# Expert rows from transposes of h2T, and a ring of four output buffers, in an RWKV and mixture-of-experts layer

**Profile.** The page is one execution under the profiler, slowest core; times in us unless marked ns, Lnnn a source line. Parts: engine busy times, 40 slices in busy tenths (PEclk is TensorE's granted clock), DMA queues, the critical chain, the costliest instruction groups (busy, mean ns, idle before and its releaser), DMA issues. The chain is left out here.

```text
span 931.1 us, 18531 instructions
## 1 busy us (share of the span) xinstructions
PE 738.3 (79%) x4769; PEld 603.1 (65%) x4769; DVE 654.9 (70%) x2593; ACT 351.8 (38%) x825; POOL 591.1 (63%) x884
## 2 busy tenths in 40 slices
PE   3879989887988888988889641599999999888700
PEld 1456777566766765776667631499999998878600
DVE  1888998898888879888989645255555554344368
ACT  2433444533543454345343221244444443333200
POOL 5334668877887787788778667255555554544644
PEclk9999999999999999999999655699999999999955
DMA  5894000000000000000000001476777775655299
GB/s 139 332 415 164 1 10 19 22 14 20 15 21 12 24 16 15 17 19 21 15 19 22 18 28 56 159 226 225 227 230 229 229 226 182 205 178 163 91 262 278
DMA packets 68965, 106.23 MB, mean 114 GB/s; under 512 B 9655, under 2 KB 52499, under 8 KB 67888
## 3 DMA queue, kind: packets, MB, share of 16 engines
q1 hardware_dynamic: 51824, 84.42, 28.2%
q0 software_dynamic: 8640, 17.06, 5.4%
q10 hardware_dynamic: 8448, 4.20, 1.5%
HBM read 65.07 MB, written 41.49 MB: 114 GB/s over the span
## 5 line engine op out<-in xcount | busy, mean ns | idle before, releaser
L656 ACT ACTIVATE hid<-bank,wts 128x256 f32<-128x256 f32 x284 | 118.4, 471 | 186.8 <-PE bank L865 185.6
L535 POOL DMA_INDIRECT back<-yo,dest x142 | 139.6, 983 | 58.3 <-issue 57.3
L523 POOL DMA_INDIRECT sent<-pay,slot x128 | 135.7, 1060 | 35.8 <-issue 33.1
L865 PE MATMUL bank<-gotT,wts 128*128 128x256 f32 x568 | 139.1, 389 | 13.2 <-DVE gotT L1179 12.8
L754 PEld LDWEIGHTS scores<-R,K 128*128 128x128 f32 x896 | 118.2, 202 | 45.9 <-issue 28.9
L754 PE MATMUL scores<-R,K 128*128 128x128 f32 x896 | 132.1, 294 | 19.0 <-issue 10.8
L875 PEld LDWEIGHTS bank<-wts,hid 128*128 128x128 f32 x1136 | 138.6, 193 | 3.8
L875 PE MATMUL bank<-wts,hid 128*128 128x128 f32 x1136 | 138.8, 276 | 0.0
L865 PEld LDWEIGHTS bank<-gotT,wts 128*128 128x128 f32 x568 | 104.5, 194 | 28.0 <-issue 13.3
L480 POOL TENSOR_TENSOR K<-K,total 128x256 f32<-128x256 f32 x96 | 73.6, 767 | 53.1 <-PE scores L754 52.9
L1016 DVE TENSOR_TENSOR R<-R,total 64x256 f32<-64x256 f32 x192 | 85.9, 447 | 18.1 <-PE scores L754 16.5
(11 more groups left out here) (198 smaller groups left out, 1504.4 us busy)
## 6 DMA issues: line engine op xcount, KB each, us to landing
wts<-in_ffn_w_dram SPq DMA_DIRECT2D x71, 578.0 KB, 4.3
sent<-hid SPq DMA_DIRECT2D x8, 1320.0 KB, 18.8
got<-sent SPq DMA_DIRECT2D x71, 132.0 KB
back<-hid SPq DMA_DIRECT2D x8, 1024.0 KB, 19.5
hid<-back SPq DMA_DIRECT2D x32, 256.0 KB, 4.0
x_all<-in_attn_query_dram SPq DMA_DIRECT2D x16, 256.0 KB, 2.7
out_dram<-x_all ACTq DMA_DIRECT2D x16, 256.0 KB, 3.9
back<-yo,dest POOLq DMA_INDIRECT x142
```

The costliest lines, as they stand in the source:

```text
L523: g.indirect_dma_start(out=sent[:, :], out_offset=bass.IndirectOffsetOnAxis(ap=slot[:, q, k:k + 1], axis=0), in_=pay[:, q, k // TOPK, :], ...
L535: g.indirect_dma_start(out=back[:, :], out_offset=bass.IndirectOffsetOnAxis(ap=dest[:, i, j:j + 1], axis=0), in_=yo[:, i % 2, j, :], in_of ...
L656: a.activation(hid[:, i % 2, f, 0:BLK], bank[2 * (i % 2) + h][:, (f % 2) * BLK:(f % 2 + 1) * BLK], ACT.Gelu_apprx_tanh, bias=wts[:, i, B1_ ...
L865: last = m.matmul(bank[2 * (i % 2) + h][:, (f % 2) * BLK:(f % 2 + 1) * BLK], wts[:, i, f * P:(f + 1) * P], gotT[:, i % 2, 0:BLK], start=Tr ...
```

**Timings so far.**

- median of 3 runs: 925.3 us
- profiled execution, its own time: 933.17 us
- span of the profile: 931.1 us
- busy PE / DVE / POOL / ACT: 79% / 70% / 63% / 38%
- attention stage, experts stage, end: about 0 to 565, 590 to 872, 872 to 931 us

**Reference program.**

```python
mod = (silu(c) @ wmod).reshape(8, 6, 1, 128)
sa, ca, ga, sb, cb, gb = (mod[:, i] for i in range(6))
ga = (2 * (ga >= 0) - 1) * maximum(abs(ga), 0.25)        # gb likewise
h = layernorm(x) * (1 + ca) + sa
x = x + ga * attention(h)      # token shift, LoRA mixes, WKV6 recurrence (2 heads of 64), group norm, W_o
h = layernorm(x) * (1 + cb) + sb
# ffn(h): top-2 of 8 experts, 128 -> 512 -> 128, capacity 1.25
logits = h @ wr.T
vals, idx = top_k(logits, 2);  gating = softmax(of the two)
xg = h[dispatch]                                          # rows of h for each expert, in order of arrival
y = (gelu(xg @ w1 + b1) @ w2 + b2) * gate
x = x + gb * segment_sum(y, dispatch)
```

**Modification.** The rows for the experts are no longer made by POOL. PE transposes `h2T` back to token-major into B5, and ACT copies B5 into `pay`. The turn of `yn` and its copy out move from slot 10 to slot 11. `mod_rows` keeps only the two gate rows. In the experts stage the computed rows go through four buffers instead of two, and the destinations are computed in float into `dest_f` and converted into `dest` when the buffer is free.

```diff
-        mod_rows = sb("mod_rows", [P, B, 4, C])
+        mod_rows = sb("mod_rows", [P, B, 2, C])
+        dest_f = sb("dest_f", [P, 4, BJ])
+        rows_out = yo[:, :, :, :].rearrange("p a (b j) c -> p (a b) j c", j=BJ)
-        outs = [sem(f"outs{i}") for i in range(2)]
+        outs = [sem(f"outs{i}") for i in range(4)]
 # POOL, rear
-                if slot_no == 6:
-                    until(pool, scat[q], 16 * SUB * TOPK * b)
-                    pool.wait_ge(S["xn2_ready"], r + 1)
-                    ...
-                    take_wait(pool, 2)
-                    g.tensor_tensor(scaled[:, :, :], xn2[:, :, :],
-                                    mod_rows[:, bass.ds(b, 1), CB_R, :].to_broadcast([P, SUB, C]), ALU.mult).then_inc(S["pay_scaled"], 1)
-                if slot_no == 8:
-                    pool.wait_ge(S["pay_scaled"], r + 1)
-                    take_wait(pool, 3)
-                    g.tensor_tensor(pay[:, q, :, 0:C], scaled[:, :, :],
-                                    mod_rows[:, bass.ds(b, 1), SB_R, :].to_broadcast([P, SUB, C]), ALU.add).then_inc(S["pay_ready"], 1)
 # POOL, send_back
-                                         in_=yo[:, i % 2, j, :], in_offset=None,
-                                         bounds_check=TOPK * TOK - 1, oob_is_err=False).then_inc(outs[i % 2], 16)
+                                         in_=rows_out[:, i, j, :], in_offset=None,
+                                         bounds_check=TOPK * TOK - 1, oob_is_err=False).then_inc(outs[i], 16)
 # ACT, row copies at the start; tail; rear
-                        a.activation(mod_rows[:, i, :, :]..., (B5, B7)[i % 2], ACT.Copy).then_inc(S["rows_sb"], 1)
+                        a.activation(mod_rows[:, i, :, :]..., (B5, B7)[i % 2][:, 0:2 * C], ACT.Copy).then_inc(S["rows_sb"], 1)
-                if slot_no == 10:
+                if slot_no == 11:
                     act.wait_ge(S["ynT_ready"], t + 1)
                     a.activation(ynT[:, :], B5, ACT.Identity, bias=vecs[:, LNB:LNB + 1], scale=vecs[:, LNW:LNW + 1])...
                 if slot_no == 6:
                     act.wait_ge(S["ln2_rstd"], r + 1)
-                    until(act, S["pay_scaled"], r)
+                if slot_no == 10:
+                    until(act, scat[q], 16 * SUB * TOPK * b)
+                    act.wait_ge(S["h2_ready"], r + 1)
+                    a.activation(pay[:, q, :, 0:C], B5.rearrange("p (j c) -> p j c", c=C), ACT.Copy).then_inc(S["pay_ready"], 1)
 # PE, row matmuls at the start; tail; rear
-                        m.matmul((B5, B7)[i % 2], silu_rep[:, i, :], wmod_s[:, 2 * C:6 * C], start=True, stop=True).then_inc(S["rows_mm"], 1)
+                        m.matmul((B5, B7)[i % 2][:, 0:C], silu_rep[:, i, :], wmod_s[:, 2 * C:3 * C], start=True, stop=True)
+                        m.matmul((B5, B7)[i % 2][:, C:2 * C], silu_rep[:, i, :], wmod_s[:, 5 * C:6 * C], start=True, stop=True).then_inc(S["rows_mm"], 1)
-                if slot_no == 10:
-                    until(pe, S["route_step"], ROUTE_STEPS * (t - 1) + 1)
+                if slot_no == 11:
+                    until(pe, S["pay_ready"], t)
                     pe.wait_ge(S["yn_ready"], t + 1)
                     turn(B5, yn[:, :, :].rearrange("p (j h) d -> p j (h d)", h=H)).then_inc(S["ynT_ready"], 1)
+                if slot_no == 10:
+                    pe.wait_ge(S["route_step"], ROUTE_STEPS * r + 1)
+                    for j in range(SUB):
+                        last = m.transpose(B5[:, j * C:(j + 1) * C], h2T[:, j * P:(j + 1) * P], ident[:, :])
+                    last.then_inc(S["h2_ready"], 1)
 # DVE
-                v.tensor_scalar(mod_rows[:, :, CB_R, :], mod_rows[:, :, CB_R, :], 1.0, None, ALU.add).then_inc(S["fix_step"], 1)
 # DVE, weigh
-                until(dve, outs[q], outs_before(n, i, g))
-                v.tensor_tensor(yo[:, q, 0:BJ, :], ...
+                until(dve, outs[i], 16 * BJ * g)
+                v.tensor_copy(dest[:, i, :], dest_f[:, i, :])
+                v.tensor_tensor(rows_out[:, i, :, :], ...
 # DVE, experts, ahead of is_first
-                until(dve, outs[q], outs_before(n, i, g) - 16 * BJ)
-                v.scalar_tensor_tensor(out=dest[:, i, :], ...
+                v.scalar_tensor_tensor(out=dest_f[:, i, :], ...
```

More of the change, by code:

```diff
@@ L158, in build @@
         SA, CA, SB, CB = range(4)
-        mod_rows = sb("mod_rows", [P, B, 4, C])
-        GA_R, SB_R, CB_R, GB_R = range(4)
+        mod_rows = sb("mod_rows", [P, B, 2, C])
+        GA_R, GB_R = range(2)
         x_all = sb("x_all", [P, TILES * SUB, C])
@@ L268, in build @@
             "y_sb lny_stat lny_aggr lny_eps lny_pow lny_rstd yn_ready ynT_ready ynT_sb o_ready x2_ready ln2_stat ln2_aggr ln2_eps ln2_pow ln2_rstd "
-            "xn2_ready h2T_ready h2T_sb pay_scaled pay_ready lg_ready route_step gap_ready  pos_ready gexp_ready slot_step gates_ready slot_ready "
+            "xn2_ready h2T_ready h2T_sb h2_ready pay_ready lg_ready route_step gap_ready  pos_ready gexp_ready slot_step gates_ready slot_ready "
             "gotT_ready gotT_sb up_ready b1_ready gelu_ready down_ready meta_step meta_ready yo_step yo_ready send_step table_step counted table_ready "
@@ L309, in level_total @@
             return total[:, q, at:at + n]
-        def outs_before(n, i, g):
-            return 16 * BJ * (2 * g + i // 2)
         block = ctx.enter_context(nc.Block())
@@ L390, in _ @@
             block_steps(sp, BLOCKS, loads)
-            for p in range(2):
-                sp.wait_ge(outs[p], 16 * BJ * ((BLOCKS + 1 - p) // 2))
+            for i in range(4):
+                sp.wait_ge(outs[i], 16 * BJ * ((BLOCKS + 3 - i) // 4))
             by_choice = back.rearrange("(k n j p) c -> k n p j c", k=TOPK, p=P, j=SUB)
@@ L495, in rear @@
                     rstd(mv2, rstd2, eps_1, SUB, "ln2", r)
-                if slot_no == 6:
-                    until(pool, scat[q], 16 * SUB * TOPK * b)
-                    pool.wait_ge(S["xn2_ready"], r + 1)
-                    if isinstance(r, int) and r == 0:
-                        pool.wait_ge(S["wo_ready"], 1)
-                    take_wait(pool, 2)
-                    g.tensor_tensor(scaled[:, :, :], xn2[:, :, :],
-                                    mod_rows[:, bass.ds(b, 1), CB_R, :].to_broadcast([P, SUB, C]), ALU.mult).then_inc(S["pay_scaled"], 1)
-                if slot_no == 8:
-                    pool.wait_ge(S["pay_scaled"], r + 1)
-                    take_wait(pool, 3)
-                    g.tensor_tensor(pay[:, q, :, 0:C], scaled[:, :, :],
-                                    mod_rows[:, bass.ds(b, 1), SB_R, :].to_broadcast([P, SUB, C]), ALU.add).then_inc(S["pay_ready"], 1)
             def late(slot_no, u, q, b):
@@ L593, in front @@
                         act.wait_ge(S["rows_mm"], i + 1)
-                        a.activation(mod_rows[:, i, :, :].rearrange("p k c -> p (k c)"), (B5, B7)[i % 2], ACT.Copy).then_inc(S["rows_sb"], 1)
+                        a.activation(mod_rows[:, i, :, :].rearrange("p k c -> p (k c)"), (B5, B7)[i % 2][:, 0:2 * C], ACT.Copy).then_inc(S["rows_sb"], 1)
                 if slot_no == 9:
@@ L945, in fix_rows @@
                 dve.wait_ge(S["rows_sb"], B)
-                v.tensor_scalar(mod_rows[:, :, CB_R, :], mod_rows[:, :, CB_R, :], 1.0, None, ALU.add).then_inc(S["fix_step"], 1)
-                fix_gate(GA_R, 1)
+                fix_gate(GA_R, 0)
                 v.tensor_tensor(wo_b[:, :, :], mod_rows[:, :, GA_R, :], wo_s[:, :].unsqueeze(1).to_broadcast([P, B, C]), ALU.mult).then_inc(S["wo_ready"], 1)
@@ L1156, in _ @@
             block_table()
-            fix_gate(GB_R, 4)
+            fix_gate(GB_R, 3)
             def weigh(n, i, g):
@@ L1164, in weigh @@
                 dve.wait_ge(S["down_ready"], n + 1)
-                until(dve, outs[q], outs_before(n, i, g))
-                v.tensor_tensor(yo[:, q, 0:BJ, :], bank[4 + q][:, 0:BLK].rearrange("p (j c) -> p j c", c=C),
+                until(dve, outs[i], 16 * BJ * g)
+                v.tensor_copy(dest[:, i, :], dest_f[:, i, :])
+                v.tensor_tensor(rows_out[:, i, :, :], bank[4 + q][:, 0:BLK].rearrange("p (j c) -> p j c", c=C),
                                 wts[:, i, B2_AT:B2_AT + C].unsqueeze(1).to_broadcast([P, BJ, C]), ALU.add).then_inc(S["yo_step"], 1)
@@ L1170, in weigh @@
                 for j in range(BJ):
-                    last = v.tensor_scalar(yo[:, q, j, :], yo[:, q, j, :], gate[:, i, j:j + 1], None, ALU.mult)
+                    last = v.tensor_scalar(rows_out[:, i, j, :], rows_out[:, i, j, :], gate[:, i, j:j + 1], None, ALU.mult)
                 last.then_inc(S["yo_ready"], 1)
@@ L1190, in experts @@
                 v.tensor_tensor(gate2[:, :], is_second[:, :], got[:, i, :, COL_G2], ALU.mult).then_inc(s, 1)
-                v.scalar_tensor_tensor(out=dest[:, i, :], in0=is_second[:, :], scalar=float(TOK), in1=got[:, i, :, COL_TOK],
```

(1 more changed line is left out.)

**Outcome.** New time over old: 0.973, so faster.

The changed kernel takes 900.7 us (median of 4 executions, 897.8 to 902.6). Ratio to the kernel before: 0.973, 95% interval 0.969 to 0.978, so about 25 us are gained from 925 us. The times of the kernel before vary from execution to execution (925.0, 961.1, 925.3 and 963.5 us beside this result), and the ratio leaves the long ones out.

The account below looks back on a forecast made before the run. The prediction took no single engine to bound attention, where engines wait for each other, and PE to bound the experts stage. Its sum was 925.3 - 12 (attention) - 6 (experts) - 2 (start) = 905 us, range 889 to 921.

Parts of the forecast that it names:

- POOL's `pay` and its take_wait: Attention stage: POOL's second operation, ahead of the K multiply PE's scores wait for; removing it gains the full 1.46 us a tile.
- `scaled`: Attention stage: POOL's first operation, 1.27 us, where POOL would mostly wait for DVE's statistics; removing it gains 0.3 us a tile.
- Four more transposes: Attention stage: PE's added work to make the expert rows, claimed to cost 0.6 us a tile.
- Net 17 us: Attention stage: 1.1 us a tile over 16 tiles, cut to 12 us since DVE, 83% busy, is waited for next.
- Start about 2 us: Start of the kernel: smaller row matmuls, half-width copies and one DVE pass less give about 2 us.
- DVE's 88 us of waits: Experts stage: DVE's waits for scatters to land, claimed nearly all harmless because gotT is copied a block ahead.
- a ring of four: Experts stage: four output buffers remove some 6 us of PE's 10.4 us of waiting for gotT.
- The other side: Attention: PE's `ynT` turn stalls 1.6 us more a tile than saved, experts give nothing, about 945 us; slower by over 2%: 0.08.

**Why the prediction was right in its number, and where a step failed.**

The prediction was 905 us, in a range of 889 to 921; the kernel took 900.7 us against 925.3, ratio 0.973 [0.969, 0.978]. The two causes are these. In the attention stage PE had been waiting for GpSimd (POOL), and moving POOL's two operations a tile to TensorE and ScalarE (PE and ACT) took away those waits: the first expert block begins 12.4 us earlier, and with POOL's two operations done again beside the new ones 10.9 us of it were given back. In the experts stage the gain, 18.1 us in the two traces, came from moving VectorE's (DVE's) wait for landed scatters from ahead of the gates (the early wait, ahead of `is_first`) to just before the output write (the late wait), and not in the first place from the four buffers: with two buffers and the late wait the stage took 267.8 us, with four buffers and the early wait 275.0 us, against 267.6 us for the changed kernel on the latter's chip. What made the late wait possible is `dest_f`: the early wait guarded `dest`, which the scatters of four blocks before still read, and with the destinations kept in `dest_f` first, `dest` is overwritten only behind the late wait.

- *POOL's `pay` and its take_wait, 1.46 us a tile, are felt in full, `scaled` with 0.3 us.* Right in kind, too large in size. Both operations put back cost 10.9 us, 0.68 us a tile, not 1.76; with only `scaled` put back it was 3.3 us, 0.21 us a tile, so `pay` was worth 0.48. Four traces of kernels that differ from the changed one only in the experts' part reach the first block 2.4 to 5.3 us earlier than it; against them both operations cost 0.83 to 1.01 us a tile and `scaled` alone 0.36 to 0.54, so only the sum is firm as being well under 1.76, and `scaled` may have been worth more than was forecast. The place was right for `pay`: PE's waits ahead of the scores for POOL's late multiply of K, which they read (10.3 us before, 120 to 540 us), vanish when `pay` goes.
- *Four more transposes cost PE 0.6 us a tile.* With transposes and copy left out the first block came 7.0 us earlier, 0.44 us a tile, and only 2 to 5 us earlier than in those four traces. Mis-sized too.
- *Net 17 us, cut to 12 because DVE is the next to be waited for.* Its own terms (1.46 + 0.3 - 0.6 us, 16 times) make 18.6 us. Measured 12.4 us with the start, where 12 and 2 were forecast, of which about 10.5 us are tiles: the time from one tile's slot computation to the next fell from 29.70 to 29.00 us (first to last of 16, over 15). That this part of the sum held was luck in its terms: the relief and the price were both too large, and a cut by judgement was put on top. The "33 us a tile" was loose; it is 29.7.
- *Start about 2 us.* The first tile's slots came 2.2 us earlier in one trace of the changed kernel, 0.7 us in another.
- *DVE's 88 us of waits for scatters are nearly all harmless, since gotT is copied a block ahead; a ring of four removes some 6 us.* This is the step that failed: 6 us were forecast, and the stage became 18.1 us shorter in the traces. The waits are harmless one at a time, while the landing comes within the block. They are not once a late landing makes DVE do two blocks back to back: POOL then issues four scatters in a row, the next wait is 4 to 6 us long, and the block-ahead copy is used up. In the kernel before this ran from 770 us on: PE was busy 69.05 of the 80 us between 780 and 860, and 160 of 160 us from 600 to 760. The prediction read the row of 10.4 us as a small thing spread over the stage. And the cure was not the depth of the ring but the place of the wait. The 12 us missed here stayed inside the range of 889 to 921.
- *The other side, 945 us by a stalled `ynT` chain, that is, PE held up at the turn of `yn` until the logits copy, the transposes and the `pay` copy are done.* PE waited 3.1 us in all, two times, for the `pay` copy ahead of that turn (120 to 540 us). It did not come about. By its own figures (925.3 + 16 x 1.6 - 2) it would have been 949 us.

The Trainium skill, page Perfetto Trace Analysis, section Optimization Strategy, says that a gap that repeats on the engine that should be saturated can mean too few buffers. Here the repeating gap was there (PE up to 2.0 us for gotT in the kernel before, in the paired stretch), and the runs decide for the place of the wait: two buffers with the late wait have no such gap, four with the early wait have it, up to 1.8 us. With two buffers and the late wait DVE did fall into pairs from 802 us on, waiting up to 3.7 us for a landing, though PE stayed busy to the end of the stage; with four buffers and no early wait it never did, in six traces.

The late landings themselves: the median from issue to landing of a scatter was 2.8 us in the even stage of the changed kernel (620 to 840 us) and 3.4 us in the stage that was in pairs from 603 us on (two buffers, early wait, 640 to 840 us), up to 4.4 and 4.3 us. The Trainium skill, page DMA: Bandwidth & Descriptors, section Anatomy of one DMA — SWDGE (gpsimd) path, puts a fixed cost of about 2.0 us on such a transfer, most of it the wait for the write's receipt from memory. The medians here, 2.8 and 3.4 us, lie above that and agree with it as a floor.

What stays open is what sets off the first late landing (the lasting pairs began at 603, 770, 796 and 797 us in the four traces with the early wait), why blocks that had begun to pair at 608 us in the kernel before came back to even, and why the landings of four scatters in a row keep the next wait at 5 us. That the weight and row loads then also come in pairs is in the trace; that they cause it was not tried. Also open: two traces of the changed kernel reach the first block at 579.6 and 580.1 us, the four of kernels that differ from it only in the experts' part at 574.3 to 577.2. And the experts' part alone, put into the kernel before, gave 8.6 us by the medians (916.7 against 925.3 us), while its stage was 19.5 us shorter in the trace; that its worth depends on how early an execution of the kernel before falls into pairs is likely and not shown.

**What to carry to other kernels.**

Before a helper engine's work is moved, read which of its operations stands ahead of what the main engine waits for, and expect a fraction of its duration: here 4.0 us of POOL time a tile (two operations of 1.27 us and what stood ahead of them) gave 0.7 to 1.0 us a tile. When an in-order engine waits for a store or scatter, put the wait right before the instruction that overwrites the buffer and let everything else go ahead of it; if that instruction stands early, as the write of `dest` did, a small second buffer lets it move down. A wait placed early can turn one late landing into a lasting pairing of blocks. Where a wait row is large but "harmless", look for the longest single wait and for the stretch in which it sits: totals over a stage hide a pattern that starts late.

**What the runs showed of the hardware that was not expected.**

The same program can run the same stage in two rhythms. With the early wait, blocks came every 3.7 us evenly (TensorE busy 40 of 40 us), or in pairs 7.8 to 10.1 us apart, mostly 8.4 to 9.4 (in the kernel before, pairs began at 840.9 and 849.8 us), with TensorE busy 33 to 36 of 40 us. In all four traces with the early wait a last stretch in pairs went on, but for a few single blocks, to the end of the stage. Nothing in the clock explains it: the granted clock was 1.00, 2.4 GHz, in both kinds of stretch. Only in the kernel before did it fall to 0.50 for 3.4 us, from 834.0 us, after TensorE had been busy 10.59 of the 14 us since 820, and by then the pairs had gone on for over 60 us.

GpSimd's multiply of 128x512 float32 took 1.27 us; VectorE's addition of the same shape in the attention stage (into `x_all`, one input from PSUM) took 0.69 us by the median. The Trainium skill, page GPSIMD Engine Reference, section 4.1 Engine selection, states about twice the time for operations of two inputs, and these two agree with 1.8. At the end of the program VectorE's addition of `x_all` and `hid`, of the same shape, took 1.52 us by the median, so the ratio does not hold everywhere in this trace. ScalarE's copy of 128x512 out of PSUM took 0.60 us, and with TensorE's four transposes of 0.60 us it replaced two GpSimd operations.
